# Batch 1's inner exponentials: one ScalarE instruction for each tile, with bias and row sum, in place of a subtraction, four wide exponentials and a row reduction

### What does this kernel compute?

```python
attn_in = jnp.tanh(jnp.einsum('bsd,da->bsa', hidden, W1) + b1)
scores = jnp.einsum('bsa,a->bs', attn_in, v)
mask = jnp.where(pt == 0, prefix_m[None], jnp.where(pt == 1, postfix_m[None], cloze_m[None]))
masked_scores = jnp.where(mask, scores[:, None, :], NEG_INF)
p = jax.nn.softmax(masked_scores, axis=-1)
cnt = jnp.sum(mask, axis=-1).astype(hidden.dtype)
pooled = jnp.einsum('bjl,bld->bjd', p, hidden) / cnt[..., None]
x = x + pooled
```

### What was edited?

For batch 1 VectorE forms the negated row maximum `nrmax` (128x16) and subtracts nothing from `prob`. ScalarE takes the exponentials with 16 instructions of 128x128, each with its column of `nrmax` as bias and with the row sum as second output, written into a column of `zin`. The reduction over `prob` is left out for batch 1. Batch 0 is as before.

```diff
--- before.py
+++ after.py
@@ -255,6 +255,7 @@
             wlog = sb1("wlog", [P, B, NT])
             wcol = sb1("wcol", [P, B, NT])
             zin = sb1("zin", [P, B, NT])
+            nrmax = sb1("nrmax", [P, NT])
             zout = sb1("zout", [P, B, NT])
             rnorm = sb1("rnorm", [P, B, NT])
             typ_i = sb1("typ_i", [P, B], I32)
@@ -679,6 +680,14 @@
                             act.activation(bx[:, :, NT * i:NT * i + NT].bitcast(F32R), blog[:], ACT.Exp)\
                                .then_inc(bexp_act, 1)
 
+                    def prob_exps_summed(b):
+                        act.wait_ge(prob_sub, NG * b + 1)
+                        for c in range(NT):
+                            ins = act.activation(prob[:, c], prob[:, c], ACT.Exp, bias=nrmax[:, c:c + 1],
+                                                 accum_out=zin[:, b, c:c + 1])
+                            if c % GT == GT - 1:
+                                ins.then_inc(prob_act, 1)
+
                     def prob_exps(b):
                         for j in range(NG):
                             act.wait_ge(prob_sub, NG * b + j + 1)
@@ -859,7 +868,7 @@
                     scale_beside(1)
                     weights(1, 3)
                     block_exps(1)
-                    prob_exps(1)
+                    prob_exps_summed(1)
                     sums_raw(1)
                     sums_hi(1)
                     mix_local(2)
@@ -1364,6 +1373,10 @@
                         across = rmax[:, b].rearrange("p (c o) -> p c o", o=1)
                         ve.tensor_tensor(blog[:], blog[:], across.broadcast_to([P, NT, NT]), ALU.subtract)\
                           .then_inc(blog_set, 1)
+                        if b == B - 1:
+                            ve.tensor_scalar(nrmax[:], rmax[:, b], -1.0, None, ALU.mult).then_inc(prob_sub, 1)
+                            block_low(b)
+                            return
                         for j in range(NG):
                             if j == 2:
                                 block_low(b)
@@ -1386,7 +1399,8 @@
 
                     def normalise(b):
                         ve.wait_ge(prob_act, NG * (b + 1))
-                        link(ve.tensor_reduce(zin[:, b], prob[:], AX.X, ALU.add))
+                        if b < B - 1:
+                            link(ve.tensor_reduce(zin[:, b], prob[:], AX.X, ALU.add))
                         link(ve.tensor_tensor(zin[:, b], zin[:, b], zout[:, b], ALU.add))
                         link(ve.tensor_tensor(rnorm[:, b], zin[:, b], cnt[:, b], ALU.mult))
                         link(ve.reciprocal(rnorm[:, b], rnorm[:, b]))
```

### What does the profiler show before the change?

How to read it: one execution, slowest core, us unless ns; L and a number is a source line. 1 busy time by engine, 2 the same in 40 slices (tenths; PEclk the granted TensorE clock), 3 DMA queues, 4 the chain that set the end, 5 groups by cost and what they waited for, 6 DMA issues and landing times.

```text
span 735.7 us, 7942 instructions
## 1 busy us (share of the span) xinstructions
PE 673.4 (92%) x2808; PEld 493.6 (67%) x2808; DVE 541.0 (74%) x737; ACT 353.5 (48%) x710; POOL 178.3 (24%) x220
## 2 busy tenths in 40 slices
PE   4969979165899999999999999999999999999996
PEld 1545444133677877878687868787877788687874
DVE  2665888776898588759766986697578758775964
ACT  0143377445355634653474357344724553465144
POOL 5002456665152300320132022102310310021001
PEclk9989999677899999999999999999999999999999
DMA  7896899679930970294049306721780050013001
GB/s 214 288 352 199 162 235 310 199 133 334 327 64 0 172 115 0 76 188 80 1 105 181 58 1 142 160 42 52 136 157 1 0 115 2 0 27 89 0 2 57
DMA packets 52470, 87.87 MB, mean 119 GB/s; under 512 B 8256, under 2 KB 10304, under 8 KB 52430
## 3 DMA queue, kind: packets, MB, share of 16 engines
q0 software_dynamic: 16896, 33.56, 27.8%
q1 hardware_dynamic: 32046, 53.79, 20.7%
q10 hardware_dynamic: 3488, 0.01, 0.3%
HBM read 64.27 MB, written 23.09 MB: 119 GB/s over the span
## 4 chain that ended last, share of the span: by engine, by line
PE 77%; DVE 7%; DMA 6%; POOL 3%; ACT 3%; issue 2%; SPq 1%; POOLq 0%; ACTq 0%; DVEq 0%
PE bank L1054 20%; PE bank L1056 20%; PE bank L1055 20%; PE bank L1094 3%; PE bank L1110 3%; PE bank L955 3%; PE bank L1157 2%; PE bank L1119 2%; DMA xr<-beside_scratch 2%; PE bank L1084 2%; DMA local_scratch<-xts 2%; DMA beside_scratch<-xb 2%; PE bank L1050 1%; DMA xts<-in_xT 1%; POOL xts L545 1%
## 5 line engine op out<-in xcount | busy, mean ns | idle before, releaser
L592 POOL TENSOR_TENSOR rs_a<-ss_a,consts 128x1 f32<-128x1 f32 x32 | 12.9, 404 | 196.9 <-ACT hb L743 196.1
L1513 DVE TENSOR_TENSOR_SCAN tr<-alpha,carry,tr 128x512 f32<-128x512 f32 x48 | 58.9, 1271 | 0.0
L1507 DVE SCALAR_TENSOR_TENSOR tr<-wgb,blend_w,mod 128x512 f32<-128x512 f32 x64 | 46.0, 750 | 10.7 <-ACT mod L768 9.8
L1054 PE MATMUL bank<-xh,wg_l 128*128 128x512 f32 x128 | 52.8, 413 | 0.0
L1054 PE MATMUL bank<-th,wg_l 128*128 128x512 f32 x128 | 52.0, 406 | 0.0
L1056 PE MATMUL bank<-xh,wg_h 128*128 128x512 f32 x128 | 50.1, 391 | 0.0
L1055 PE MATMUL bank<-xl,wg_h 128*128 128x512 f32 x128 | 50.1, 391 | 0.0
L1056 PE MATMUL bank<-th,wg_h 128*128 128x512 f32 x128 | 50.1, 391 | 0.0
L1055 PE MATMUL bank<-tl,wg_h 128*128 128x512 f32 x128 | 49.9, 390 | 0.0
L545 POOL TENSOR_TENSOR xts<-xb 128x2040 f32<-128x2040 f32 x8 | 29.7, 3713 | 64.1 <-DVE xb L1402 53.0
L783 ACT ACTIVATE carry<-tr 128x2 f32<-128x2 f32 x32 | 6.5, 203 | 72.6 <-DVE tr L1513 72.6
(11 more groups left out here) (247 smaller groups left out, 1987.1 us busy)
## 6 DMA issues: line engine op xcount, KB each, us to landing
x2b<-beside_scratch POOLq DMA_DIRECT2D x12, 1024.0 KB, 9.3
xr<-rows_scratch POOLq DMA_DIRECT2D x10, 1024.0 KB, 10.3
xb<-in_x SPq DMA_DIRECT2D x8, 1024.0 KB, 14.5
beside_scratch<-xb SPq DMA_DIRECT2D x8, 1024.0 KB, 9.8
result<-xr SPq DMA_DIRECT2D x7, 1024.0 KB, 4.4
local_scratch<-xts SPq DMA_DIRECT2D x6, 1024.0 KB, 11.4
x2b<-local_scratch SPq DMA_DIRECT2D x6, 1024.0 KB, 5.5
x2b<-rows_scratch POOLq DMA_DIRECT2D x6, 1024.0 KB, 15.0
```

What stands on the lines that cost most here:

```text
L1054: pe.matmul(acc, wl, xh_, start=start, stop=False)
L1507: ve.scalar_tensor_tensor(t[:, d], w, blend_w[:, d, k:k + 1], mod[:, d], ALU.mult, ALU.mult).then_inc(tr_in, 1)
L1513: ve.tensor_tensor_scan(t[:, d], alpha[:, 1 + d:2 + d].broadcast_to([P, GN]), t[:, d], 0.0 if first else carry[:, k, 1 + d:2 + d], ALU.mul ...
```

### How fast was the old version?

| | |
|---|---|
| median of 3 runs | 736.37 us (736.3 to 740.94) |
| profiled execution, its own time | 737.53 us |
| its span | 735.7 us |
| TensorE busy | 673.4 us (92%) |
| VectorE busy | 541.0 us (74%) |
| ScalarE busy | 353.5 us (48%) |
| GpSimd busy | 178.3 us (24%) |
| chain that ended last, by engine | TensorE 77%, VectorE 7%, DMA 6%, GpSimd 3%, ScalarE 3% |

### Faster or slower?

Run time went up by 0.67%.

The changed kernel takes 741.74 us (median of 8 runs, 741.16 to 741.88), the kernel before in the same comparison 736.57 us. The ratio is 1.0067, with a 95% interval from 1.0049 to 1.0084: the change makes the kernel 0.5 to 0.8% slower. The kernel before repeats itself less well: 21 of its 62 runs beside the kernels of this document took 739.1 to 741.7 us and the others 734.7 to 738.2 us, no trace of a longer one was kept, and what sets them apart is open. The profiled execution took 741.88 us, its span is 740.1 us.

A forecast was written before the change was run, and what follows sets the result against it. A relay of ScalarE, VectorE, GpSimd and DMAs, not TensorE, was taken to set the fourth layer's start. Of 5.5 us more on ScalarE, 3 to 3.5 us were kept: 736.4 + 3.1 = 739.5 us, range 734.8 to 743 us.

The forecast's parts named there:

- ScalarE's cost: On ScalarE, sixteen exponentials of 0.30 us, each with a 0.19 us accumulator read, take about 8 us, 5.5 us more than before.
- That part of the delay returns, so that 3 to 3.5 of 5.5 us stay: Past ScalarE's exponentials, part of the 5.5 us delay is won back on VectorE, leaving 3 to 3.5 us.
- The two returns that it named: On VectorE, the 5.57 us multiplication may run without GpSimd beside it, and the missing reduction lets batch 1's first rows catch up.
- That all steps come later by the same 5.5 us: Block sums' copy, mix, evictions, weight rounding, GpSimd's low part and the DMA behind it all come 5.5 us later.
- VectorE's relief off the path: VectorE loses four subtractions and a reduction, some 4.7 us, which hardly lies on the path since VectorE waits there anyway.
- The delay passes through GpSimd's low part of the weight and the DMA behind it: ScalarE's 5.5 us delay also moves GpSimd's low part and the 13.42 us DMA behind it, ahead of the fourth layer.
- The strongest rival: DMAs' slack swallows ScalarE's delay while VectorE keeps the reduction's 2.28 us, giving about 734 us; no separate chance given.

### Why was the prediction right, by two errors that partly cancel?

The prediction said slower, 739.5 us, within 734.8 and 743 us; the kernel took 741.7 us. Direction and range held, and the increase was put at 3.1 us where 5.2 us were measured. That the number came this near is in part luck: the delay on ScalarE was put 1.7 us too high, and what becomes of it further on was put as a loss of some 2.4 us where it gained 2.1 us.

**The main cause, shown.** The sixteen exponentials with row sum keep ScalarE 3.8 us longer, and its rounding of a weight ends 6.1 us later. In GpSimd's order the weight's low part, which needs that rounding, stands ahead of a critical DMA (the accumulation of neighbouring rows into `xr`). GpSimd waits 9.49 us instead of 1.06 us, the DMA lands 6.0 us later, and the fourth layer starts 5.9 us later (all counted from the start of the block exponentials). With that DMA issued ahead of the wait, and everything else of the change left in, the changed kernel took 736.12 us (ratio to the kernel before 0.9989, 0.9969 to 1.001). The kernel before with its DMA moved in the same way took 735.15 us, so that some 1.0 us of the 5.2 us remains between the two.

**ScalarE's cost: term mis-sized.** The prediction took 0.30 us for an exponential of 128 columns and 0.19 us for the read of the accumulator, one after the other, about 8 us in all and 5.5 us more than before. One exponential took 0.386 us and one read 0.187 us, but they overlap: a pair starts every 0.385 us, and what follows the sixteen pairs starts 3.8 us later. Without row sums an exponential starts every 0.29 us, so the 0.30 us met the pace, though not the length, and the term put too high is the read, which adds 0.09 us and not 0.19 us. The Trainium skill, "ScalarE: Activation LUTs", What ACT_TABLE_LOAD costs, gives about 280 ns + 0.833 ns for each column where the bias is one value for each partition, and an overlap of about 93 ns back to back. From these the estimate is 387 ns for 128 columns and 294 ns from one start to the next, and the traces agree with both.

**That part of the delay returns, so that 3 to 3.5 of 5.5 us stay: wrong.** Nothing returned on the path, the delay grew. TensorE, which has the block sums' matmul ahead of its other work, stood idle for 3.7 us and then ran 6.1 us at half clock (a granted clock of 0.50, the level of 1.2 GHz), so that 3.0 us at that matmul became 6.1 us at the transposes behind it. The prediction had not followed TensorE's order. With four extra matmuls in the gap the clock stayed at 1.00, and the stretch from the block sums' matmul to those transposes shrank from 7.19 to 4.22 us. The two returns that it named did come, beside the path: the stencil's multiplication ran alone (2.29 us instead of 5.57), after a wait of 7.54 us instead of 2.22, and VectorE began to add batch 1's first rows 2.0 us sooner (21.3 us after the start of the block exponentials against 23.3). That all steps come later by the same 5.5 us didn't hold either: the block sums' copy came 3.8 us later, the evictions and the rounding 6.1 us.

**VectorE's relief off the path: right.** With VectorE relieved and ScalarE's work as before, the kernel took 736.37 us, ratio 0.998 (0.9954 to 1.0006), and the fourth layer started 0.1 us sooner.

**The delay passes through GpSimd's low part of the weight and the DMA behind it: right.** Moving that DMA ahead of the low part, and nothing else, brought the changed kernel from 741.7 to 736.12 us.

**The strongest rival,** that the DMAs have slack to swallow ScalarE's delay (about 734 us), is refuted for the order as it stands: the DMA took as long as before (13.26 us against 13.42) and landed 6.0 us later, with the DMA engines busy at only 0.04 from 105 to 110 us, ahead of its issue.

**What stays open.** Removing the gap or the half clock alone did not help: the kernel with an earlier block-sum copy took 742.4 us, the one with filler matmuls 742.27 us. In both the critical DMA was issued 2.6 to 4 us sooner and then took 15.4 to 16.3 us instead of 13.3. Their traces show it level with or behind two stores; that this order is what lengthened it was not tried by itself. So the split of the 5.2 us between ScalarE's 3.8 us and TensorE's gap and clock can't be given. In the changed kernel with the DMA ahead of the wait the half clock also lasted less long (5.79 us in place of 7.19 us for the same stretch), so a part of its gain, up to 1.4 us in its trace, may be the clock's. And a third of the runs of the kernel before took 739.1 us or more, while none of the 12 with the DMA moved ahead took over 736.9 us; whether the same DMA is behind that was not looked into.

### What carries over to other kernels?

Before work is moved to an engine that looks less busy, follow its order downstream: who stands in line behind it, and does one of them issue a DMA? Here a wait stood in front of a DMA issue that needed nothing of what was waited for, and ScalarE's lateness became lateness of the transfer; moving the issue ahead of the wait took away all but about 1 us of the cost. And one wide ScalarE instruction isn't four narrow ones: 512 columns went at 0.61 us, four times 128 columns at 1.54 us with row sums.

### What did the runs show of the hardware that had not been expected?

- The read of ScalarE's accumulator lasts 0.187 us but adds only 0.09 us to a series of exponentials (a pair every 0.385 us, an exponential alone every 0.29 us), because it overlaps on both sides.
- TensorE fell to a granted clock of 0.50 after 3.7 us without work and ran the next 6.1 us at it. After a gap of 2.26 us, in the kernel without row sums, it also dropped (0.70 on average over the next 5.6 us), and after one of 3.77 us, in the changed kernel with the DMA moved, it stood at 0.50 for 3.0 us only. Extra matmuls in the gap kept it at 1.00.
- The accumulating DMA of 1 MB took 13.3 us when issued 0.60 us ahead of a store of 1 MB with two more transfers behind it, 15.4 us when 0.26 us ahead, and 16.3 us when 0.95 us behind. In the changed kernel with this DMA moved, where the next store came 10.3 us after it, it took 10.5 us. This fits the Trainium skill, "DMA: Bandwidth & Descriptors", Queues, rings and completion order, by which an engine takes turns between its queues; that this alone makes the difference was not shown.
- A subtraction of GpSimd over 512 columns took 1.29 us while VectorE added a product from TensorE's bank to `x`, and 2.85 us when it began beside VectorE's stencil, and a VectorE multiplication of 16 columns (`rnorm`) that came while GpSimd issued the DMA and summed channels took 4.87 us in place of 0.17. The Trainium skill, "GPSIMD Engine Reference", Specifications, states that the two share their SBUF interfaces and contend when a VectorE instruction has two inputs in SBUF, as this multiplication has; the trace agrees.
